# PSUM slots in turn, weights divided by the largest, and 2048-wide multiply-adds and tanh in an oscillatory attention kernel

### What does this kernel compute?

```python
DIM, N_HEADS, HEAD_DIM = 256, 16, 16          # x is (8, 1024, 256) float32
FREQS = [31.0, 37.0, 41.0, 43.0, 47.0]
sim = jnp.einsum('bhid,bhjd->bhij', q, k) / sqrt(hd) / temp
scores = jnp.zeros_like(sim)
for fi, freq in enumerate(FREQS):
    a = alpha[:, fi][None, :, None, None]
    p = phi[:, fi][None, :, None, None]
    scores = scores + a * jnp.sin(TWO_PI * sim / freq + p)
w = jax.nn.sigmoid(scores)
w = w / (jnp.sum(w, axis=-1, keepdims=True) + 1e-10)
out = jnp.einsum('bhij,bhjd->bhid', w, v)
```

### What was edited?

The weights of a head are divided by the one of largest magnitude, which is moved to the first place with its frequency and its phase (a table made once in the projection and passed through DRAM). Half of this largest weight is the scale of the tanh, so the first multiply is gone and the first multiply-add takes the first sine as its addend. Two units make a pair: the sines of both lie side by side, and each multiply-add and tanh takes 2048 elements. Frequencies take the PSUM slots strictly in turn over units and heads, each fill being three ahead of its sine; the loop over heads on PE and ACT therefore has six heads a turn and not two. The product with V is placed behind the fill that follows the fourth sine of an odd unit; it reads the pair before the one whose tanh is issued in that unit. The q side is scaled by a per-partition operand and not by a constant.

```diff
+                v = nc.vector
+                size, top, first, other, kept = (tab_w[:, n, :] for n in range(5))
+                work = [tab_w[:, n, :] for n in range(5, 8)]
+                tabs = Chain(dve, tab_step, 0, TAB_STEPS, 0)
+                step = tabs.step
+                for f in range(NF):
+                    step(v.memset(tab[:, 1, f:f + 1], 1.0 / FREQS[f]))
+                dve.wait_ge(tab_in, 32)
+                step(v.scalar_tensor_tensor(size, tab[:, 0, :], -1.0, tab[:, 0, :], ALU.mult, ALU.max))
+                step(v.tensor_reduce(top[:, 0:1], size, AX.X, ALU.max))
+                step(v.tensor_scalar(size, size, top[:, 0:1], None, ALU.is_equal))
...
+                step(v.tensor_scalar(top[:, 1:2], top[:, 0:1], TINY, None, ALU.is_lt))
+                step(v.tensor_tensor(top[:, 2:3], top[:, 1:2], tab[:, 0, 0:1], ALU.add))
+                step(v.reciprocal(top[:, 3:4], top[:, 2:3]))
+                step(v.tensor_scalar(tab[:, 0, 1:NF], tab[:, 0, 1:NF], top[:, 3:4], None, ALU.mult))
+                step(v.tensor_scalar(tab[:, 0, 0:1], tab[:, 0, 0:1], 0.5, None, ALU.mult))
...
+                v.tensor_tensor(tab[:, 3, :].bitcast(F32R), work[0], tab[:, 2, :], ALU.subtract).then_inc(tab_done, 1)
+                tabs.close()
...
-                        nc.vector.tensor_scalar(q_hl[:, f, 0, :].bitcast(F32R), whole, 1.0 / FREQS[f], None,
+                        nc.vector.tensor_scalar(q_hl[:, f, 0, :].bitcast(F32R), whole, rate[:, m, f:f + 1], None,
                                                 ALU.mult).then_inc(q_step, 1)
                     for f in range(NF):
                         dve.wait_ge(q_step, NF * (KC * b + m) + f + 1)
-                        nc.vector.scalar_tensor_tensor(q_hl[:, f, 1, :].bitcast(F32R), whole, 1.0 / FREQS[f],
+                        nc.vector.scalar_tensor_tensor(q_hl[:, f, 1, :].bitcast(F32R), whole, rate[:, m, f:f + 1],
                                                        q_hl[:, f, 0, :], ALU.mult, ALU.subtract).then_inc(q_split, 1)
...
-        wave = sb("a_wave", [P, 2, NF, L])
-        weight = sb("a_weight", [P, RING, L])
+        wave = sb("a_wave", [P, 2, NF, 2, L])
+        weight = sb("a_weight", [P, RING, 2, L])
...
+        def heads_in_turn(eng, body):
+
+            for g in range(8):
+                body(g, g % 2, g % 3)
+            with eng.Fori(1, HEADS // 6 - 1, 1) as six:
+                for j in range(2, 8):
+                    body(6 * six + j, j % 2, j % 3)
+            for g in range(HEADS // 6 * 6 - 4, HEADS + 1):
+                body(g, g % 2, g % 3)
+
...
-        SLOT = [0, 1, 2, 0, 1]
-        FILLED_AT = [2, 3, 1, 4, 5]
+        SLOTS = 3
+        slot_of = lambda r, s, f: (r * U * NF + s * NF + f) % SLOTS
...
-                def fill_next(n, s, k, i):
-
-                    if not unit_in(n + 1):
-                        return
-                    if s < U - 1:
-                        fill(n + 1, s + 1, k, i)
-                    else:
-                        fill(n + 1, 0, 1 - k, i)
-
-                def times_v(n, t, g, k):
-
-                    pe.wait_ge(squashed, n + 2)
+                def fill_ahead(n, s, k, r, f):
+
+                    if f + SLOTS < NF:
+                        fill(s, k, r, f + SLOTS)
+                    elif s < U - 1:
+                        fill(s + 1, k, r, f + SLOTS - NF)
+                    elif unit_in(n + 1):
+                        fill(0, 1 - k, r + 1, f + SLOTS - NF)
+
+                def times_v(p, t, g, k):
+
+                    pe.wait_ge(squashed, p + 1)
                     if t == 0:
                         pe.wait_ge(v_loaded[k], v_loads(g, k))
                         wait_pos(pe, out_ready, g)
                     for c in range(4):
                         last = nc.tensor.matmul(ps_out[VP * c:VP * (c + 1), :], v_r[:, k, t + c // 2, :],
-                                                weight[:, (t + c // 2) % RING, halved(c % 2)], start=(t == 0), stop=(t == U - 2))
+                                                weight[:, t // 2, c // 2, halved(c % 2)], start=(t == 0), stop=(t == U - 2))
                     last.then_inc(weighted, 1)
 
                 pe.wait_ge(cleared, 9)
                 pe.wait_ge(fixed_in, 16 * 16)
                 pe.wait_ge(qk_loaded[0], LOADS)
-                fill(0, 0, 0, 2)
-                fill(0, 0, 0, 0)
-                fill(0, 0, 0, 1)
-
-                def body(g, k):
+                for f in range(SLOTS):
+                    fill(0, 0, 0, f)
+
+                def body(g, k, r):
                     for s in range(U):
                         n = g * U + s
-                        if main(g):
-                            pe.wait_ge(sines, NF * n + 1)
-                            fill(n, s, k, 3)
-                            pe.wait_ge(sines, NF * n + 2)
-                            fill(n, s, k, 4)
-                            pe.wait_ge(sines, NF * n + 3)
-                            if s == U - 1 and unit_in(n + 1):
-                                pe.wait_ge(qk_loaded[1 - k], loads_of(g + 1, 1 - k))
-                            fill_next(n, s, k, 2)
-                            pe.wait_ge(sines, NF * n + 4)
-                            fill_next(n, s, k, 0)
-                        if s % 2 and s >= 3 and main(g):
-                            times_v(n - 3, s - 3, g, k)
-                        if s == 1 and after(g):
-                            times_v(n - 3, U - 2, g - 1, 1 - k)
-                        if main(g):
-                            pe.wait_ge(sines, NF * n + NF)
-                            fill_next(n, s, k, 1)
-                heads_of(pe, body)
+                        for f in range(NF):
+                            if main(g):
+                                pe.wait_ge(sines, NF * n + f + 1)
+                                if s == U - 1 and f == NF - SLOTS and unit_in(n + 1):
+                                    pe.wait_ge(qk_loaded[1 - k], loads_of(g + 1, 1 - k))
+                                fill_ahead(n, s, k, r, f)
+                            if f != NF - 2:
+                                continue
+                            if s in (5, 7) and main(g):
+                                times_v(PAIRS * g + s // 2 - 2, s - 5, g, k)
+                            if s in (1, 3) and after(g):
+                                times_v(PAIRS * g + s // 2 - 2, U - 5 + s, g - 1, 1 - k)
+                heads_in_turn(pe, body)
 
             @block.scalar
             def _(act):
                 act.wait_ge(setup, 1)
                 nc.scalar.activation(warm[:, 1:2], warm[:, 0:1], ACT.Silu)
 
-                def body(g, k):
+                def body(g, k, r):
                     for s in range(U):
                         n = g * U + s
                         for f in range(NF):
-                            if f == 4 and (after(g) or s >= 1) and (main(g) or s == 0):
-                                act.wait_ge(summed, n)
-                                tile = weight[:, (s - 1) % RING, :]
-                                nc.scalar.activation(tile, tile, ACT.Tanh, scale=0.5).then_inc(squashed, 1)
+                            if f == 4 and s % 2 and (after(g) or s > 1) and (main(g) or s == 1):
+                                p = PAIRS * g + s // 2 - 1
+                                act.wait_ge(summed, p + 1)
+                                tile = weight[:, (s // 2 - 1) % PAIRS, :, :].rearrange("p a l -> p (a l)")
+                                nc.scalar.activation(tile, tile, ACT.Tanh, scale=head_c[:, k if s > 1 else 1 - k, 0:1]).then_inc(squashed, 1)
                             if not main(g):
                                 continue
-                            if f == 0:
-                                wait_pos(act, summed, n - 1)
-                            act.wait_ge(filled, NF * n + FILLED_AT[f])
-                            nc.scalar.activation(wave[:, s % 2, f, :], ps_turn[SLOT[f]][:].rearrange("p a b -> p (a b)"),
+                            if f == 0 and s % 2 == 0:
+                                wait_pos(act, summed, PAIRS * g + s // 2 - 1)
+                            act.wait_ge(filled, NF * n + f + 1)
+                            nc.scalar.activation(wave[:, s // 2 % 2, f, s % 2, :], ps_turn[slot_of(r, s, f)][:].rearrange("p a b -> p (a b)"),
                                                  ACT.Sin, scale=TURN_IN).then_inc(sines, 1)
-                heads_of(act, body)
+                heads_in_turn(act, body)
 
             @block.vector
             def _(dve):
                 v = nc.vector
 
...
-                    ins.then_inc(phase_step, 1)
-                    dve.wait_ge(phase_step, count)
-                dve.wait_ge(table_in, 32)
...
+                dve.wait_ge(table_in, 48)
                 for i in range(2):
-                    v.tensor_copy(phase_rows[:, i, :].bitcast(F32R), phase_hl[:, i:i + 1].broadcast_to([HF, L])).then_inc(phase_step, 1)
-
```

(132 more changed lines are left out.)

### What does the profiler show before the change?

How to read it: one execution, slowest core, us unless ns; L and a number is a source line. 1 busy time by engine, 2 the same in 40 slices (tenths; PEclk the granted TensorE clock), 3 DMA queues, 4 the chain that set the end, 5 groups by cost and what they waited for, 6 DMA issues and landing times. The chain is left out here.

```text
span 7685.7 us, 139488 instructions
## 1 busy us (share of the span) xinstructions
PE 6453.2 (84%) x48057; PEld 4156.2 (54%) x48057; DVE 6887.9 (90%) x7386; ACT 5960.5 (78%) x6386; POOL 155.8 (2%) x217
## 2 busy tenths in 40 slices
PE   6459999999999999999999999999999999945555
PEld 3335555555555555555555555555555555524444
DVE  5659999999999999999999999999999999957776
ACT  1059999999999999999999999999999999931112
POOL 0000000000000000000000000000000000000000
PEclk8779999999999999999999999999999999976666
DMA  7821111111111111111111111111111111121120
GB/s 304 353 84 40 42 42 42 41 41 40 41 40 40 41 42 42 42 41 41 40 40 40 40 41 42 42 41 41 41 40 40 40 40 42 42 58 51 52 52 19
DMA packets 320072, 438.72 MB, mean 57 GB/s; under 512 B 156596, under 2 KB 187220, under 8 KB 319000
## 3 DMA queue, kind: packets, MB, share of 16 engines
q1 hardware_dynamic: 314648, 432.80, 17.7%
q0 software_dynamic: 5376, 5.30, 0.3%
HBM read 284.10 MB, written 153.75 MB: 57 GB/s over the span
## 5 line engine op out<-in xcount | busy, mean ns | idle before, releaser
L562 DVE SCALAR_TENSOR_TENSOR a_weight<-a_wave,a_head_c,a_weight 128x1024 f32<-128x1024 f32 x4096 | 5263.0, 1285 | 296.6 <-ACT a_wave L537 127.5
L537 ACT ACTIVATE a_wave<-a_ps_turn 128x1024 f32<-128x1024 f32 x5120 | 4926.4, 1033 | 597.1 <-PE a_ps_turn L465 597.1
L465 PE MATMUL a_ps_turn<-a_q_r,a_k_r 64*128 64x512 f32 x20480 | 3771.5, 413 | 632.1 <-ACT a_wave L537 529.2
L465 PE MATMUL a_ps_turn<-a_q_r,a_rounder 64*128 64x512 f32 x20480 | 3205.5, 390 | 0.0
L465 PEld LDWEIGHTS a_ps_turn<-a_q_r,a_k_r 64*128 64x128 f32 x20480 | 1920.2, 184 | 2347.9 <-ACT a_wave L537 1776.8
L465 PEld LDWEIGHTS a_ps_turn<-a_q_r,a_rounder 64*128 64x128 f32 x20480 | 1932.7, 185 | 249.6
L531 ACT ACTIVATE a_weight<-a_weight 128x1024 f32<-128x1024 f32 x1024 | 1097.0, 1071 | 7.5 <-DVE a_weight L562 6.1
L586 DVE TENSOR_SCALAR a_weight<-a_wave,a_head_c 128x1024 f32<-128x1024 f32 x1024 | 765.5, 748 | 55.8 <-ACT a_wave L537 55.8
L485 PE MATMUL a_ps_out<-a_weight,a_v_r 128*32 128x512 f32 x4096 | 546.4, 605 | 7.0 <-ACT a_weight L531 6.4
L444 POOL COPY a_head_c<-a_table 128x5 f32 (+1 forms) x128 | 64.3, 503 | 6203.3 <-DVE a_weight L562 6203.2
L485 PEld LDWEIGHTS a_ps_out<-a_weight,a_v_r 128*32 128x32 f32 x4096 | 80.7, 108 | 193.3 <-ACT a_weight L531 140.3
(11 more groups left out here) (212 smaller groups left out, 1904.2 us busy)
## 6 DMA issues: line engine op xcount, KB each, us to landing
q_d<-p_q_hl SPq DMA_DIRECT2D x80, 1024.0 KB, 8.5
a_q_r<-q_d SPq DMA_DIRECT2D x256, 320.0 KB
a_k_r<-k_d SPq DMA_DIRECT2D x512, 128.0 KB
a_q_r<-q_d SPq DMA_DIRECT2D x256, 160.0 KB
k_d<-p_k_hl SPq DMA_DIRECT2D x8, 4096.0 KB, 15.5
a_k_r<-k_d SPq DMA_DIRECT2D x512, 64.0 KB
o_d<-a_out SPq DMA_DIRECT2D x512, 34.0 KB
num<-o_d SPq DMA_DIRECT2D x32, 512.0 KB
```

Source lines behind the costliest of these rows:

```text
L465: last = nc.tensor.matmul(ps_turn[SLOT[f]][:, half, :], exact(w(rows[half])), exact(q_r[rows[half], k, f, :]), start=(i == 0), stop=(i == 3))
L537: nc.scalar.activation(wave[:, s % 2, f, :], ps_turn[SLOT[f]][:].rearrange("p a b -> p (a b)"), ACT.Sin, scale=TURN_IN).then_inc(sines, 1)
L562: return v.scalar_tensor_tensor(weight[:, s % RING, :], wave[:, s % 2, f, :], head_c[:, k, f:f + 1], weight[:, s % RING, :], ALU.mult, ALU ...
```

### What were the times without the change?

| | |
|---|---|
| time, median of 3 runs | 7689.26 us (7687.89 to 7692.23) |
| the profiled execution | 7687.41 us, span 7685.7 us |
| PE busy | 6453.2 us (84%) |
| DVE busy | 6887.9 us (90%) |
| ACT busy | 5960.5 us (78%) |
| sines, ACT L537 | x5120, mean 1033 ns, 597.1 us idle before them, released by PE |
| tanh, ACT L531 | x1024, mean 1071 ns |
| first multiply, DVE L586 | x1024, mean 748 ns |
| granted TensorE clock | mean 0.945 |

### What did the forecast say?

DVE nearly full, plus slot-order waits, bounded the attention; after, three engines nearly level. From 12.3 to 11.1 us a pair, 512 x (12.3 - 11.1) = 614 less, about 8 back: 7689 - 606 = 7083, say 7080 us, range 6970 to 7270.

### Faster or slower?

New time over old: 0.9255, so faster.

| | before | after |
|---|---|---|
| time, median | 7688.58 us (7686.77 to 7692.23, 4 runs) | 7116.45 us (7112.27 to 7120.99, 4 runs) |
| ratio to before | | 0.9255 (95% interval 0.9239 to 0.9271) |
| span of the profiled execution | 7685.7 us | 7118.2 us |
| first sine of the attention | 471.67 us | 475.31 us |
| first load of the routed block | 6818.51 us | 6249.19 us |

The kernel is 572 us faster, and all of it lies between the first sine and the routed block: 6346.8 us before, 5773.9 us after.

What follows compares the result with a forecast made beforehand.

Steps and rivals of the forecast that it cites:

- DVE was nearly full: Attention before the change: DVE busy 477.2 of the window's 500 us, ACT 456.8, PE 458.2.
- the slot order added waits of ACT for PE: Attention before the change: the order of the PSUM slots makes ACT wait for PE; no separate size given.
- The size of a 2048-wide multiply-add: DVE in the attention: expected 2.35 us each, at most 2.57; four make 9.4 us a pair.
- ACT becomes the limit: Attention after the change: DVE stops limiting at 9.4 us a pair, while ACT needs 10.9.
- slots in turn leave the sines unbroken: PE fills in the attention: a slot's turn takes 2.4 us, under three sines, 2.73, so sines should run unbroken.
- the wide tanh was put at 1.8 us: ACT in the attention: 1.90 us for an activation 2032 wide, less 0.13 overlap, about 1.8 us.
- some waits among three nearly level engines: Attention: PE's recorded 11.3 us a pair leaves three engines nearly level, so 11.1 us a pair was taken.
- the ACT terms: ACT in the attention, a pair: ten sines and one tanh, 9.1 + 1.8 = 10.9 us.
- the work on the table at the start: Before the attention: 45 small steps, each some 0.2 us, and the way through DRAM give back about 8 us.
- The forecast way to a slower kernel: PE in the attention: fills that can't overlap make 13.7 us a pair, about 8400 us; chance of slower 0.05.

### Why was the prediction right, and where it was off?

The main cause of the 572 us: two limits of nearly the same height, the turn of the PSUM slots and DVE's work, were taken away together. With the slot order alone the kernel took 7589.1 us (100 less than before), with everything but the slot order 7558.2 us (131 less), with both 7116.5 us. Before, a pair of units took 12.30 us, and what ended ACT's idle time was PE (597.1 us), hardly ever DVE (7.5 us before the tanh). With the slots in turn and DVE at its old work, its multiply and four multiply-adds came every 5.95 us without a gap, 11.9 a pair and the copy of the result besides, and ACT's tanh waited for DVE (364.2 us). With the old slots ACT idled 0.4 us in each unit behind a fill that could not start sooner, and lost the overlap of the sine behind the break: 12.07 us a pair. Even the 0.23 us gained there seem to come from the product with V, which before held up a fill in every second unit (ACT idle 0.66 us, not 0.38) and now falls beside the wide tanh; that move alone was not run. The 100 us of the slot order are net of the price of its longer loop (below). Without both limits a pair takes 11.05 us, and ACT is the limit.

Point by point. That DVE was nearly full and that the slot order added waits of ACT for PE was right. That DVE was what held the kernel before was not: the slots did, and DVE lay 0.2 to 0.3 us a pair below them. The size of a 2048-wide multiply-add, forecast at 2.35 us, was measured at 2.352. That ACT becomes the limit was right: it is busy 496 of 500 us, and DVE waits for it. That slots in turn leave the sines unbroken was right within a turn of the loop. The forecast of 7080 us lies 36 under the 7116 measured.

Three terms were off. First, the wide tanh was put at 1.8 us until the next sine and the pair of units at 10.9 us of ACT; the trace shows 1.89 and 11.05, the rest of the difference being sines 0.92 us apart and not 0.91. The tanh after reads its scale from a tile, and before it was a constant. With the tanh left 1024 wide and the scale from the tile one took 1.04 us until the next start, against 0.95 before, so the operand is the likely 0.09 us; a wide tanh with a constant scale was not run. The Trainium skill, "ScalarE: Activation LUTs", section "What ACT_TABLE_LOAD costs", states that each per-partition pointer operand of an activation adds about 93 ns; by that rule the 0.09 us is this operand, and the trace agrees.

Second, the forecast took 11.1 us a pair, 0.2 above its 10.9, in expectation of some waits among three nearly level engines. In a steady pair there were none. The stage as a whole took 11.28 us a pair. Of the 0.23 above 11.05, 0.16 (81 us) is the loop: once in each turn of six heads, every 269 us, PE stood 2.8 us without an instruction, then ran its fills at half pace for almost 3 us (granted clock 0.60 over four microseconds), and ACT idled. The rest, some 35 us, fits the end of the stage, where 37 us pass from the start of the last sine to the routed block. With two heads a turn, and slots that start anew every two heads behind the wide tanh, the kernel took 7035.7 us, 81 less, and the instruction queue moved 0.46 MB instead of 6.91. The step that failed here was to look at the order of the slots and not at the longer loop that it was bought with. The Trainium skill, "Runtime: NRT & Kernel Launch", section "Instruction fetch mechanics", states that a taken branch to a target outside the fetched window must load it by DMA before the engine goes on, and gives PE a larger instruction buffer than the others. The traces agree for the long loop (2.82 us, 6.91 MB); the two-head loop, which branches three times as often, shows no such stall (0.46 MB in all). So that the time came within 36 us was in part luck: 102 us were allowed for waits that did not come, and they covered most of what the ACT terms (77 us) and the unseen stalls (81 us) cost.

Third, the work on the table at the start was put at 8 us, though 45 steps of 0.2 us are 9 before the way through DRAM; the first sine moved from 471.7 to 475.3 us, by 3.6.

Not foreseen at all: the parts that relieve DVE stand in for each other. With the multiply put back on DVE, 2048 wide (657 us of its time), the attention ended at the same microsecond (the routed block began at 6249.6 against 6249.2 us); that kernel took 7160.9 us, 44 more, all of it behind the attention in code that is the same, and the cause of that stays open. With the multiply-adds back at 1024 elements the kernel took 7113.6 us, no more than with 2048. One relief was enough to bring DVE under ACT's 11.05 us a pair. The wide tanh, on the engine that is now the limit, was worth 91 us (7207.4 us with two tanh of 1024). That holds against narrow ones that read their scale from a tile, 2.08 us for two; with the constant scale of the kernel before two took 1.90 us, so the width only wins back what the scale from the tile costs.

The forecast way to a slower kernel, fills that do not overlap, 13.7 us a pair, did not come: in the window after, ACT had no gap within a steady pair.

### What carries over to other kernels?

Where two engines are within a few per cent of each other, price a remedy for one by what the other allows: here 100 and 131 us apart, 572 together, and once the limit has moved, further relief of the old one (657 us of DVE's time) takes nothing off the stage. When a rotation needs a longer loop to come out even, count its code as well: look for the instruction queue in the page and for an engine idle on "issue" once a turn. It can be cheaper to start the rotation anew at a place where a long instruction of the limiting engine hides the odd step: here 7035.7 us against 7116.5.

### What did the runs show of the hardware that was not expected?

- A loop of six heads stalled PE at each turn (2.82 us with nothing to issue, instruction queue 422 packets, 6.91 MB); a loop of two heads did not (28 packets, 0.46 MB).
- After those 2.82 us PE's groups of four matmuls started 0.86 us apart and not 0.46 for almost 3 us, and the granted clock from 2988 to 2992 us was 0.60 (1.2 GHz for most of it) where the same stretch of the two-head loop has 1.00 (2.4 GHz).
- On an ACT without gaps the recorded duration of an instruction grows (a sine's mean from 1.033 to 1.365 us) while the starts stay 0.91 to 0.92 us apart; with the old slots put back, and ACT idle in each unit, the mean is 1.031 us again.
